# Twenty instead of nine matmuls of ones, rotation products read from PSUM, keys and values in one copy

## What was changed

- `WARM_UP` goes from 9 to 20, and two matmuls over the constants (313 columns each) are put behind the matmul of the candidates.
- VectorE reads its operands of the rotation products from the PSUM banks of the projections, not from the copies. GpSimd's products still read the copies.
- ScalarE copies keys and values of a tile in one instruction; the sums of squares of the keys read that copy and not PSUM. Waits on `v_out` become waits on `row_out`.

```diff
-WARM_UP = 9
+WARM_UP = 20
...
-            def raw_keys(t):
+            def raw_rows(t):
                 act.wait_ge(kv_ready, t + 1)
-                nc.scalar.activation(kvrow[:, t, 0:NKV], kv_bank[t][:, 0:NKV], ACT.Copy).then_inc(row_out, 1)
-
-            def raw_values(t):
-                nc.scalar.activation(kvrow[:, t, NKV:], kv_bank[t][:, NKV:], ACT.Copy).then_inc(v_out, 1)
+                nc.scalar.activation(kvrow[:, t, :], kv_bank[t][:], ACT.Copy).then_inc(row_out, 1)
...
             def key_sums(t):
+                act.wait_ge(row_out, t + 1)
                 if t >= 2:
                     act.wait_ge(k_sums, G * (t - 1))
                 for g in range(G):
                     at = slice(g * HD, g * HD + HD)
-                    nc.scalar.activation(sqk[t % 2][:, at], kv_bank[t][:, at], ACT.Square, accum_out=ms[:, t, g:g + 1]).then_inc(k_sums, 1)
+                    nc.scalar.activation(sqk[t % 2][:, at], kvrow[:, t, at], ACT.Square, accum_out=ms[:, t, g:g + 1]).then_inc(k_sums, 1)
...
-            raw_keys(0)
+            raw_rows(0)
...
-            raw_keys(1)
+            raw_rows(1)
             token_high(3)
             key_sums(1)
-            raw_values(0)
-            raw_values(1)
...
-            raw_keys(2)
+            raw_rows(2)
             key_sums(2)
...
-            raw_values(2)
-            raw_keys(3)
+            raw_rows(3)
             key_sums(3)
-            raw_values(3)
...
             def query_product(dst, kind, ready, done):
...
-                nc.vector.tensor_tensor(dst[0][:].rearrange("p (h d) -> p h d", h=H), qrow[0][:].rearrange("p (h d) -> p h d", h=H),
+                nc.vector.tensor_tensor(dst[0][:].rearrange("p (h d) -> p h d", h=H), q_bank[0][:].rearrange("p (h d) -> p h d", h=H),
...
-                nc.vector.tensor_tensor(heads(km1[t % 2][:]), heads(kvrow[:, t, 0:NKV]), rope["C"][:, TT + t:TT + t + 1, :].to_broadcast([P, G, HD]),
+                nc.vector.tensor_tensor(heads(km1[t % 2][:]), heads(kv_bank[t][:, 0:NKV]), rope["C"][:, TT + t:TT + t + 1, :].to_broadcast([P, G, HD]),
...
-                nc.vector.tensor_tensor(heads(km2[t % 2][:]), heads(kvrow[:, t, 0:NKV]), rope["S"][:, TT + t:TT + t + 1, :].to_broadcast([P, G, HD]),
+                nc.vector.tensor_tensor(heads(km2[t % 2][:]), heads(kv_bank[t][:, 0:NKV]), rope["S"][:, TT + t:TT + t + 1, :].to_broadcast([P, G, HD]),
...
+            pe.wait_ge(cst_in, 16)
+            keep_busy(kv_bank[0], 2)
+
             def project_queries(t, ks):
```

More of the change, by code:

```diff
@@ L217, in build @@
             sem(n) for n in ("q_out", "q_sums", "q_rstd", "qm1_ready", "qm1_pool", "qm2_ready", "qr_ready", "qr_pool")]
-        row_out, k_sums, k_rstd, km1_ready, km2_ready, kr_ready, kn_ready, rows_ready, v_out, values_ready = [
-            sem(n) for n in ("row_out", "k_sums", "k_rstd", "km1_ready", "km2_ready", "kr_ready", "kn_ready", "rows_ready", "v_out", "values_ready")]
+        row_out, k_sums, k_rstd, km1_ready, km2_ready, kr_ready, kn_ready, rows_ready, values_ready = [
+            sem(n) for n in ("row_out", "k_sums", "k_rstd", "km1_ready", "km2_ready", "kr_ready", "kn_ready", "rows_ready", "values_ready")]
         ms2_ready = sem("ms2_ready")
@@ L844, in keep_old_values @@
             def keep_old_values(t):
-                dve.wait_ge(v_out, t + 1)
+                dve.wait_ge(row_out, t + 1)
                 keep_old_rows(t, slice(NKV, ROW), values_ready)
@@ L1053, in transpose_keys @@
                     pe.wait_ge(k_sums, G * (t + 1))
-                    pe.wait_ge(v_out, t + 1)
+                    pe.wait_ge(row_out, t + 1)
                 for m in range(G // 2):
@@ L1078, in _ @@
             pe.wait_ge(k_sums, G * 2)
-            pe.wait_ge(v_out, 2)
+            pe.wait_ge(row_out, 2)
             keep_busy(pt_bank[1], 2)
@@ L1125, in values @@
                     pe.wait_ge(values_ready, TT)
-                    pe.wait_ge(v_out, KQ)
+                    pe.wait_ge(row_out, KQ)
                 if n == HH:
```

## The computation

```python
q, k, v = x @ Wq.T, x @ Wk.T, x @ Wv.T               # 8 query heads, 4 key heads, 64 wide
q, k = rope(rms(q, q_norm_scale), pos), rope(rms(k, k_norm_scale), pos)
k_blocks, v_blocks = scatter(k, v)                   # by table and position
p = softmax(where(allowed, q @ k_all.T * SCALE, -inf))   # window of 256
o = (p @ v_all) @ Wo.T
y1 = o @ w_up + b_up + o @ w_up_lora_a @ w_up_lora_b
y2 = relu(y1) @ w_down + b_down + relu(y1) @ w_down_lora_a @ w_down_lora_b
return x + y2
...
```

## Where the time went without the edit

| what | us |
|---|---|
| median of 3 runs (lowest to highest) | 135.42 (134.79 to 135.81) |
| the profiled execution's own time | 134.72 |
| its span on the slowest core | 132.8 |
| spans of the eight cores | 129.7 to 132.8 |
| TensorE, VectorE, ScalarE, GpSimd busy | 120.4, 108.1, 69.4, 61.2 |
| first gather of rows of `x` begins on GpSimd | 12.43 |
| such a gather from issue to landing, median | 3.4 |
| VectorE takes up the candidates at | 10.28 |
| VectorE, idle ahead of the first tile's low part | 2.60, to 19.54 |

### Profiler output for the unedited kernel

One profiled execution on the slowest core, in us unless ns is written; L12 is line 12 of the kernel. 1 busy time (PEld: TensorE's weight loads), 2 busy tenths in 40 slices (PEclk: granted clock), 3 DMA queues, 4 the chain that ended last, 5 costly groups with the idle time before them and its releaser, 6 DMA issues.

```text
span 132.8 us, 2189 instructions; the slowest of 8 cores (129.7 to 132.8 us)
## 1 busy us (share of the span) xinstructions
PE 120.4 (91%) x722; PEld 98.6 (74%) x722; DVE 108.1 (81%) x250; ACT 69.4 (52%) x203; POOL 61.2 (46%) x65
## 2 busy tenths in 40 slices
PE   5636999996899797999999999999999999999990
PEld 5513348874566486888898899999999999988870
DVE  0469929999989973979899977999999999999232
ACT  4000529998275796899696455744444444143010
POOL 2022572798979006685138435244443464633000
PEclk9985699999999999999999999999999999999999
DMA  5889457499997000799950000045544540000004
GB/s 124 192 215 337 134 181 205 135 372 333 308 320 215 1 0 0 247 243 290 283 215 1 2 0 0 5 155 149 169 158 158 163 158 0 0 0 5 0 0 158
DMA packets 5627, 18.69 MB, mean 141 GB/s; under 512 B 656, under 2 KB 1296, under 8 KB 5232
## 3 DMA queue, kind: packets, MB, share of 16 engines
q1 hardware_dynamic: 4848, 16.69, 40.6%
q0 software_dynamic: 480, 1.57, 4.1%
q10 hardware_dynamic: 288, 0.29, 0.9%
HBM read 18.03 MB, written 0.52 MB: 140 GB/s over the span
## 4 chain that ended last, share of the span: by engine, by line
PE 66%; DVE 8%; issue 3%; DVEq 0%
PE bank L991 43%; PE bank L1133 7%; PE bank L1103 4%; PE bank L1008 4%; PE bank L1115 3%; DVE kvrow L805 2%; PE bank L1202 1%; DVE km L813 1%; DVE krot L789 1%; PE bank L1056 1%; DVE sm L892 1%; PE bank L1139 1%; DVE kvrow L835 1%; DVE qrow L790 1%; DVE xgTL L739 1%
## 5 line engine op out<-in xcount | busy, mean ns | idle before, releaser
L435 POOL TENSOR_TENSOR low<-full,high 128x512 fp32r<-128x512 f32 x16 | 21.0, 1314 | 31.0 <-ACT high L583 31.0
L583 ACT ACTIVATE high<-full 128x512 fp32r<-128x512 f32 x32 | 19.6, 630 | 22.4 <-DVE full L926 22.4
L931 DVE TENSOR_TENSOR low<-full,high 128x512 fp32r<-128x512 f32 x16 | 23.9, 1492 | 0.0
L991 PE MATMUL bank<-x1H,high 128*128 128x256 f32 x64 | 18.4, 288 | 0.0
L991 PE MATMUL bank<-x1H,low 128*128 128x256 f32 x64 | 18.0, 281 | 0.0
L991 PE MATMUL bank<-x1L,high 128*128 128x256 f32 x64 | 17.9, 280 | 0.0
L926 DVE SCALAR_TENSOR_TENSOR full<-int,s_up 128x512 f32<-128x512 int32 x16 | 15.4, 962 | 0.0
L566 ACT ACTIVATE sm<-sm,shift,rstd 128x384 f32<-128x384 f32 x16 | 11.2, 701 | 3.5 <-DVE shift L898 3.5
L991 PEld LDWEIGHTS bank<-x1H,high 128*128 128x128 f32 x64 | 12.1, 189 | 1.0 <-POOL low L435 0.5
L991 PE MATMUL bank<-high,x2H 128*128 128x512 f32 x32 | 12.6, 395 | 0.0
L991 PE MATMUL bank<-high,x2L 128*128 128x512 f32 x32 | 12.6, 394 | 0.0
(11 more groups left out here) (173 smaller groups left out, 285.2 us busy)
## 6 DMA issues: line engine op xcount, KB each, us to landing
int<-w_steps SPq DMA_DIRECT2D x16, 512.0 KB, 10.2
wq_raw<-wq SPq DMA_DIRECT2D x2, 512.0 KB, 9.7
wkv_raw<-wkv SPq DMA_DIRECT2D x2, 512.0 KB, 10.9
upB_raw<-up_b SPq DMA_DIRECT2D x1, 1024.0 KB, 6.6
s_up<-s_up_in SPq DMA_DIRECT2D x1, 1024.0 KB, 9.4
wo_raw<-wo SPq DMA_DIRECT2D x1, 1024.0 KB, 7.4
xT_raw<-xT SPq DMA_DIRECT2D x1, 512.0 KB, 5.8
xo<-x_own SPq DMA_DIRECT2D x1, 512.0 KB, 14.5
```

The source lines that it names most:

```text
L435: nc.gpsimd.tensor_tensor(low_w, full_w, high_w.bitcast(F32), ALU.subtract).then_inc(low_up, 1)
L583: nc.scalar.activation(half_of(slots[j % SLOTS][HIGH], half), half_of(slots[j % SLOTS][FULL], half), ACT.Copy).then_inc(high, 1)
L931: nc.vector.tensor_tensor(low_w, full_w, high_w.bitcast(F32), ALU.subtract).then_inc(low_dn, 1)
L991: mm = nc.tensor.matmul(dst, w, m, start=(first and i == 0), stop=(last and i == len(pairs) - 1))
```

## A guess before measuring

Where the change acts first, TensorE's query projection was taken to bound the kernel. Terms of minus 2.1, minus 1.0 and plus 0.3 us gave minus 2.8; taking off a little less, it predicted 132.9 us, range 131.6 to 135.2.

## On the chip

Run time went down by 2.5%.

The changed kernel takes 131.92 us (median of 4 runs, 131.81 to 132.28) against 135.48 us for the kernel before (4 runs, 134.79 to 135.81): ratio 0.9748, 95% interval 0.9706 to 0.9791. It is 2.5% faster. The profiled execution took 131.91 us, its span on the slowest core is 130.0 us (132.8 before), and the eight cores now lie between 128.6 and 130.0 us (129.7 to 132.8 before). The rows therefore explain 2.8 us: the profiled execution of the kernel before took 134.72 us and was faster than all four that the median is taken from.

The account below looks back on a forecast made before the run.

Parts of the forecast that it names:

- The sum: Whole kernel: minus 2.1, minus 1.0, plus 0.3 us, that is minus 2.8 us; a little less was taken off.
- The clock stays full, the projection saves 2.1 us: TensorE's query projection: added matmuls fill idle time, the clock stays full, about 5.5 us in place of 7.59, minus 2.1.
- The other way: Start of TensorE: twenty ones at 0.456 us end at 10.5, candidates about 2 us late, 136.2 us; slower by over 1%: 0.06.
- The first gather has landed by then, so the transposes follow: After the query projection: the first gather, issued at 12.43 us, should have landed by 16, so transposes can follow the projection.
- Two products of 0.95 us fall to 0.41 since they read PSUM, about 1.0 us in all: VectorE's products of keys, busy stretch 20 to 38 us: read from PSUM, about 0.5 us saved twice, minus 1.0.
- One longer copy and slower sums cost 0.3 us: Keys: a 512-column copy delays them about 0.25 us; sums cost ScalarE about 0.2 a tile, mostly off the chain; plus 0.3.
- The rest only shifts: The rest of the kernel: bound by TensorE, it should only shift in time; no gain or cost counted.

## Afterwards

### Why the prediction was right

It said 132.9 us and faster; 131.92 was measured, inside its range of 131.6 to 135.2 and near its lower end. The main cause of the 2.5% is two things, each shown by itself. First, VectorE no longer queues behind GpSimd when it makes the first product of keys with the cosine table, since one operand lies in PSUM, and the operations behind it no longer meet GpSimd's: with those operands put back in SBUF alone the kernel took 133.5 us, 1.6 us more. Second, TensorE's clock is full through the query projection: with TensorE's part alone (the matmuls of ones and over the constants) the kernel took 134.1 us, 0.56% less than before (0.12 to 1.00%), and without it the changed kernel took 133.5 and 133.7 us. The sum had 2.8 us and the rows show 2.8, but its terms were off and made up for each other: the stage up to the transposes of the first gathered tile gave 1.70 and not 2.1, the stage from there to the last key transposes 1.18 and not 1.0, and the cost of 0.3 did not show. That the sum comes out so well is in part luck. The other 0.7 us of the measured 3.56 is that the profiled execution of the kernel before was a fast one (134.72 against a median of 135.48).

- *The clock stays full, the projection saves 2.1 us.* Right on the core that it was read from: 5.39 us in place of 7.59, with the granted clock at 1.00. But before the change the projection took 6.5 to 7.9 us by core, so the others had less to gain. The other way, twenty ones all at 0.456 us that delay the candidates, which was given 136.2 us without a sum that yields it, did not come: the twenty took 6.51 us, and TensorE then waited 1.33 us for the candidates' input.
- *The first gather has landed by then, so the transposes follow.* Here a step missed. The gather landed after the shorter projection, TensorE waited 0.40 us for it, and the transposes came 1.70 us sooner and not 2.1; in the mean over the eight cores only 0.95. On that core the gather itself had started at 13.12 us; the 12.43 counted on was an early one, for before the change it started at 12.17 to 13.67 by core. After the change TensorE waits for the gather on five of eight cores, and its landing bounds this stage there; on the other three the projection itself starts late, after 0.77 to 1.05 us of waiting for weights.
- *Two products of 0.95 us fall to 0.41 since they read PSUM, about 1.0 us in all.* The times came, 0.41 to 0.43 us for both on all cores, but the reason is right for the first only. The last product owes nothing to PSUM: with the products read from SBUF and all else as changed it was short too. Nor is it enough that GpSimd works: in the kernel before, a product at 29.28 took 0.41 us while GpSimd was in an operation of 128x4 elements, from 28.50 to 29.63. And the gain of the stage from the first token transposes to the last key transposes was more than that: it took 26.0 to 26.7 us on five of eight cores before (the long class), 24.3 to 24.4 on three (the short class), and 23.9 to 24.8 on all eight after. On cores where GpSimd's first operation on the sine table starts ahead of VectorE's first product, VectorE's operations meet GpSimd's all the way down: a copy of old keys took 1.25 us and not 0.44, and the scaling behind it 1.48 and not 0.41, though the change touches neither. Those went too, and the five cores of the long class gained 1.9 to 2.1 us in this stage, each against itself. Part of it came back: VectorE now waits 0.98 us for copies of transposed keys, and GpSimd's mask takes 1.82 us and not 1.11.
- *One longer copy and slower sums cost 0.3 us.* Too much: with the copy, the sums and TensorE's part as changed and the products in SBUF the ratio to before is 0.9905 (0.9870 to 0.9940), with TensorE's part alone 0.9944 (0.9900 to 0.9988); no cost can be seen.
- *The rest only shifts.* Right: from the last key transposes to the end 88.3 us before and 88.4 after.

What was not seen ahead is that the metric takes the slowest of eight cores, and that before the change five of eight were in the long class, in which GpSimd starts first, by 0.07 us on the slowest. A single wait that lets VectorE go first, with TensorE's part and no operand moved, put all eight in the short class. The two parts give more together than apart, 3.6 us against 1.2 and 1.7 by the medians. In the mean over the cores they simply add up: TensorE's part alone took the spans from 131.7 to 130.8, the rest of the change alone to 130.5, and both to 129.4. That the slowest core gains more would follow if each part alone leaves a spread that the other takes away: with TensorE's part alone five cores stay in the long class, and with the rest alone the projection takes 6.4 to 8.2 us by core. This is argued from the numbers; no run was made for it.

The Trainium skill, "SBUF — State Buffer", section "SBUF: two separate sides", says that VectorE and GpSimd share a pair of SBUF ports under an exclusive lock, that a VectorE operation with two SBUF inputs competes for it with a GpSimd operation that reads SBUF, and that whoever starts first keeps it for the whole instruction. The traces agree: 0.94 us when GpSimd was 0.07 us ahead, 0.42 when VectorE was 0.22 us ahead, and 0.43 in the midst of GpSimd's op with one operand in PSUM. Two rows go beyond the rule, and there the rows decide. GpSimd's operation of 128x4 elements holds nothing up, though it reads SBUF and starts first: in the kernel before it ran from 31.04 to 32.05, and VectorE's scaling of keys at 31.42 took its usual 0.41. And GpSimd's mask in the kernel after, which began at 32.33 while VectorE was in an operation, did not hold VectorE's copy at 32.54 (0.44 us), though it began 0.21 us ahead of it, but took 1.82 us itself; why is open.

### What to carry to other kernels

When an operation of VectorE on two SBUF tensors shows two durations (0.41 and 0.95 us here), look at what GpSimd does beside it and which of the two starts first, on every core and not only the slowest; an operand read from PSUM, or a wait that fixes who goes first, takes the long one away, and operations behind it that meet GpSimd by the same timing profit too. Work to keep TensorE's clock is free where it fits ahead of data that is still on its way, but its gain ends at the next landing: 2.2 us of the projection gave 1.7 here. With a metric of the slowest core, read the spread, which was 3.1 us before and 1.4 after, and split the time by stages on more than one core: here the slowest core's rows gave the first stage 1.70 us and the second 1.18, the mean over the cores 0.95 and 1.25.

### What the runs showed of the hardware that was not expected

The granted clock of the windows can stay at 1.00 where TensorE is plainly slow. Core 0 of the kernel before:

```profile
9.77 1.27 PE L1003 MATMUL bank<-spread,ones 128*128 128x272 f32 x2 [4.17 <-POOL spread L335]
10.84 6.54 PE L1015 MATMUL bank<-wq_raw,xT_raw 128*128 128x512 f32 x12
```

```profile
10.00:11.00 1.00, 1.00 (x3) 0.57 (x4) 1.00 (x7) 0.00 (x0) 0.00 (x0) 1.00 1.08 426
```

The candidates' matmul takes 1.27 us here and 0.73 in the kernel after, and the projection 6.54 against 5.39, yet the row says 1.00. The first nine matmuls of ones show the same: 0.456 us each at a granted 1.00 (4.21 us for nine on this core, 0.47 each), the next eleven 0.22. The duration of a matmul of known shape is the surer reading here. The Trainium skill, "TensorE: Matmul & The Clock Gate", section "Seeing it yourself", warns that clock events in traces have been seen to be unreliable; these rows agree.
